# Parking every fourth round of segment sums in SBUF, and scattering those rounds after the edge loop

### Which function is being tuned?

```python
h = jnp.maximum(_layernorm(x, axis=-1), 0.0)
hr = jnp.einsum('nd,rdo->rno', h, weight)              # 8 relations
msg = hr[edge_type, src]
agg = jax.ops.segment_sum(msg, dst, num_segments=50000)
x = x + jax.nn.relu(agg + h @ self_loop_weight + bias)
# then: attention over the edges (ATT), two mean layers (SAGE0, SAGE1), a GCN layer (GCN)
```

### What was edited?

Every fourth round (r = 3, 7, ..., 47: 12 of 49) is "held". For a held round ScalarE copies the sums not into the two-deep buffer `psum_out` but into a place of its own in `parked`, and GpSimd skips the scatter in the loop. After the loop, ahead of `fetch_dst`, GpSimd scatters the 12 held rounds, and raises a count (`kept_landed`) as each has landed. SyncE no longer waits for all scatters: it waits for those of the loop, and each load of a group's sums in the node stage reads how many rounds it needs (`due_i`) and waits until the held ones among them are in. Two setup tiles move out of `parked` to make room; the index buffer `sidx` is used four deep.

```diff
+    KEEP = 4
+    KEPT_ROUNDS = ROUNDS // KEEP
+    KEPT_AT = TILES - KEPT_ROUNDS * TPR
...
+        kept_landed = Signal(sem("kept_landed"), KEEP, rounds_landed.credit + KEEP - 1)
+        held_out = [Signal(sem(f"held_out{b}"), 16 * TPR) for b in range(2)]
...
+        def held(r):
+            return r.mod(KEEP) == KEEP - 1
+        def messages_landed(eng, r):
+            if r.mod(2) == 0:
+                wait_landed(eng, scattered[0], scattered[0].before(r.div(2), 1))
+            else:
+                wait_landed(eng, scattered[1], scattered[1].before(r.div(KEEP), 1))
...
                 elif phase == REL:
                     sp.wait_ge(s_zero_sums, 16 * ZERO_COUNT)
                     sp.wait_ge(s_zero_tables, 16 * ZEROED_TABLES)
-                    for b in range(2):
-                        sp.wait_ge(scattered[b].sem, parity_first(1, b) * 16 * TPR)
-                elif phase == SAGE0:
+                    sp.wait_ge(scattered[0].sem, parity_first(1, 0) * 16 * TPR)
+                    sp.wait_ge(scattered[1].sem, parity_first(1, 1) * 16 * TPR)
                     sp.wait_ge(s_due, 1)
...
+                    if phase == REL:
+                        gate(sp)
+                        base = rounds_landed.credit
+                        due = sp.value_load(due_i[0:1, 0, at(g)], min_val=base, max_val=base + ROUNDS)
+                        sp.wait_ge(kept_landed.sem, due)
...
                 def scatter(r):
+                    if held(r):
+                        return
...
-                            out=sums[:, :], out_offset=bass.IndirectOffsetOnAxis(ap=sidx[:, b, j:j + 1], axis=0),
+                            out=sums[:, :], out_offset=bass.IndirectOffsetOnAxis(ap=sidx[:, r.mod(KEEP), j:j + 1], axis=0),
...
+                def held_landed(d):
+                    pool.wait_ge(held_out[d % 2].sem, held_out[d % 2].per * (d // 2 + 1))
+                    pool.sem_inc(kept_landed.sem, KEEP)
+                def scatter_held(d):
+                    r = KEEP * d + KEEP - 1
+                    pool.wait_ge(seg_out.sem, seg_out.credit + r + 1)
+                    gate(pool)
+                    for j in range(TPR):
+                        t = r * TPR + j
+                        pool.indirect_dma_start(
+                            out=sums[:, :], out_offset=bass.IndirectOffsetOnAxis(ap=last_i[:, t:t + 1], axis=0),
+                            in_=parked[:, KEPT_AT + d * TPR + j, :], in_offset=None,
+                            bounds_check=bound, oob_is_err=False).then_inc(held_out[d % 2].sem, 16)
...
                     run_steps(pool, [(gather, 0), (scatter, 5)], ROUNDS, GOT, behind=GOT)
+                    pool.wait_ge(s_tails, 1)
+                    pool.wait_ge(s_zero_sums, 16 * ZERO_COUNT)
+                    for d in range(KEPT_ROUNDS):
+                        scatter_held(d)
+                        if d > 0:
+                            held_landed(d - 1)
+                    held_landed(KEPT_ROUNDS - 1)
...
                 def take_sums(r):
                     b = r.mod(2)
-                    wait_landed(act, scattered[b], scattered[b].before(r.div(2), 1))
+                    if held(r):
+                        act.wait_ge(seg_done.sem, seg_done.after(r))
+                        cells = spans[:, bass.ds(r.div(KEEP).scaled(TPR * W, KEPT_AT * W), TPR * W)]
+                        nc.scalar.activation(cells.rearrange("p (j c) -> p j c", j=TPR)[:, :, 0:D],
+                                             bank[4 + b][:, :].rearrange("p (j d) -> p j d", j=TPR), ACT.Copy)\
+                            .then_inc(seg_out.sem, 1)
+                        return
+                    messages_landed(act, r)
...
                 def scatter_indices(r):
-                    b = r.mod(2)
-                    wait_landed(dve, scattered[b], scattered[b].before(r.div(2), 1, parity_first(seg_index(phase), b)))
-                    nc.vector.tensor_copy(sidx[:, b, :], last_i[:, bass.ds(r.scaled(TPR), TPR)])\
+                    if not held(r):
+                        messages_landed(dve, r)
+                    nc.vector.tensor_copy(sidx[:, r.mod(KEEP), :], last_i[:, bass.ds(r.scaled(TPR), TPR)])\
                         .then_inc(sidx_ready.sem, 1)
```

More of the change, by code:

```diff
@@ L215, in gnn_stack_kernel @@
         type_f = early(TILES)
-        low_i = early(2, TILES).bitcast(i32).rearrange("p (n t) -> p n t", n=2)
+        low_i = sb("low_i", [P, 2, TILES], i32)
         src_parts = sb("src_parts", [P, 2, TILES], bf16)
@@ L220, in gnn_stack_kernel @@
         edge_marks = sb("edge_marks", [P, 2, TILES], bf16)
-        shifts = early(2, P).rearrange("p (n e) -> p n e", n=2)
+        shifts = sb("shifts", [P, 2, P])
         src_i = sb("src_i", [P, TILES], i32)
@@ L252, in gnn_stack_kernel @@
         e_htm = early(2, NREL, TPR * P).rearrange("p (b r e) -> p b r e", b=2, r=NREL)
+        assert taken[0] <= KEPT_AT * W
         eq = sb("eq", [P, 2, TPR, 2, P])
@@ L367, in gnn_stack_kernel @@
         rounds_landed = Signal(sem("rounds_landed"), 1, 1)
+        kept_landed = Signal(sem("kept_landed"), KEEP, rounds_landed.credit + KEEP - 1)
+        s_tails = sem("s_tails")
+        held_out = [Signal(sem(f"held_out{b}"), 16 * TPR) for b in range(2)]
         parked_ready = Signal(sem("parked_ready"), 1)
@@ L384, in gnn_stack_kernel @@
         a_acc = Signal(sem("a_acc"), 64)
-        credited = [counts_ready, dst_parked, rounds_landed, h_ready, turned, ht_ready, htm_ready, y_ready, scanned, msg_ready, seg_done, seg_out,
+        credited = [counts_ready, dst_parked, rounds_landed, kept_landed, h_ready, turned, ht_ready, htm_ready, y_ready, scanned, msg_ready, seg_done, seg_out,
                     a_h, a_turned, a_ht, a_qkv, a_q, a_logit, a_exp, a_res, a_sum, a_out, a_eq]
@@ L434, in parity_first @@
         def parity_first(phase, b):
-            return phase * (ROUNDS // 2 + 1 - b)
+            return phase * (ROUNDS // 2 + 1 - b) - (KEPT_ROUNDS if phase > 0 and b == 1 else 0)
+        def held(r):
[5 more added lines that the diff above has]
+                wait_landed(eng, scattered[1], scattered[1].before(r.div(KEEP), 1))
         def seg_index(phase):
@@ L737, in _ @@
                                     base=-(P - 1), pattern=[[-1, P]], channel_multiplier=1).then_inc(s_const, 1)
+            nc.gpsimd.memset(parked[:, KEPT_AT:TILES, D:W], 0.0).then_inc(s_tails, 1)
             bound = pool.to_reg(N - 1)
```

### What did one profiled run look like?

The page is one execution under the profiler, slowest core; times in us unless marked ns, Lnnn a source line. Parts: engine busy times, 40 slices in busy tenths (PEclk is TensorE's granted clock), DMA queues, the critical chain, the costliest instruction groups (busy, mean ns, idle before and its releaser), DMA issues.

```text
span 3597.4 us, 67721 instructions
## 1 busy us (share of the span) xinstructions
PE 2416.2 (67%) x14044; PEld 1900.9 (53%) x14044; DVE 2471.1 (69%) x10828; ACT 1719.9 (48%) x4561; POOL 2620.2 (73%) x2966
## 2 busy tenths in 40 slices
PE   5888887888466666520038887656668785666888
PEld 3444445666355555520028865545556664556777
DVE  6777777999455554438866668873339887556898
ACT  2333325777354444421124458751116664555787
POOL 5777763666788888855567778867778893777885
PEclk9999998999777777765556679985569997656999
DMA  7355546888343343348842259972239996223998
GB/s 265 124 190 215 198 165 191 272 271 263 74 63 61 62 62 62 60 80 285 283 154 52 52 155 315 306 255 52 52 89 347 338 345 224 52 52 100 317 314 283
DMA packets 328238, 638.55 MB, mean 178 GB/s; under 512 B 61072, under 2 KB 89776, under 8 KB 321992
## 3 DMA queue, kind: packets, MB, share of 16 engines
q1 hardware_dynamic: 233406, 501.99, 42.1%
q0 software_dynamic: 90944, 133.85, 16.8%
q10 hardware_dynamic: 3786, 1.65, 0.2%
HBM read 371.35 MB, written 277.50 MB: 180 GB/s over the span
## 4 chain that ended last, share of the span: by engine, by line
POOL 23%; issue 13%; DMA 6%; DVE 6%; ACT 4%; PE 2%; SPq 1%; POOLq 0%; DVEq 0%; ACTq 0%
POOL sums L802 12%; POOL got L763 7%; POOL tidx L791 4%; DMA got<-rowsg,gidx 3%; DVE out_stats L1733 2%; DMA got<-rows,gidx 2%; ACT n_h L1069 2%; PE bank L1205 1%; DVE out_mv L1740 1%; ACT e_h L943 1%; ACT out_sd L1108 1%; PE bank L1321 1%; DVE e_stats L1515 0%; SPq L664 0%; DVE den L1825 0%
## 5 line engine op out<-in xcount | busy, mean ns | idle before, releaser
L763 POOL DMA_INDIRECT got<-rows,gidx x588 | 603.2, 1026 | 236.7 <-issue 166.6
L802 POOL DMA_INDIRECT sums<-parked,tidx x588 | 590.7, 1005 | 108.9 <-POOL tidx L791 92.7
L1069 ACT ACTIVATE n_h<-ring 128x128 f32<-128x128 f32 x1176 | 482.4, 482 | 51.2 <-DVE ring L1789 43.9
L1348 PE MATMUL bank<-ring,ident 128*128 128x128 f32 x2352 | 458.2, 277 | 0.0
L1215 PE MATMUL bank<-parked 128*128 128x512 f32 x784 | 376.0, 623 | 76.8 <-DVE parked L1607 73.8
L1205 PE MATMUL bank<-ident,e_h 128*128 128x128 f32 x588 | 138.0, 379 | 381.1 <-ACT e_h L943 379.9
L816 POOL DMA_INDIRECT attsums<-ring,sidx x196 | 312.8, 1596 | 79.4 <-issue 63.0
L1348 PEld LDWEIGHTS bank<-ring,ident 128*128 128x128 f32 x2352 | 360.8, 194 | 0.0
L1499 DVE COPY gidx<-src_i 128x4 int32 (+1 forms) x225 | 43.0, 191 | 452.9 <-DMA got<-rows,gidx 210.3
L1321 PE MATMUL bank<-ident,n_h 128*128 128x128 f32 x1176 | 197.2, 291 | 193.8 <-ACT n_h L1069 172.8
L1345 PE MATMUL bank<-w_t,n_ht 128*128 128x128 f32 x1568 | 280.4, 292 | 65.0 <-DMA ring<-sums 64.4
(11 more groups left out here) (192 smaller groups left out, 6687.2 us busy)
## 6 DMA issues: line engine op xcount, KB each, us to landing
ring<-sums SPq DMA_DIRECT2D x392, 264.0 KB
ring<-rows SPq DMA_DIRECT2D x343, 264.0 KB, 4.9
rows<-ring SPq DMA_DIRECT2D x294, 264.0 KB
ring<-attsums SPq DMA_DIRECT2D x98, 264.0 KB
rowsg<-ring SPq DMA_DIRECT2D x98, 264.0 KB
ring<-rowsg SPq DMA_DIRECT2D x98, 264.0 KB
sums<-parked SPq DMA_DIRECT2D x16, 1584.0 KB
attsums<-parked SPq DMA_DIRECT2D x16, 1584.0 KB
```

Source lines behind the costliest of these rows:

```text
L763: pool.indirect_dma_start(out=got[:, b, j, 0:width], out_offset=None, in_=table[:, :], in_offset=bass.IndirectOffsetOnAxis(ap=gidx[:, b, j ...
L802: pool.indirect_dma_start(out=sums[:, :], out_offset=bass.IndirectOffsetOnAxis(ap=tidx[:, t % 16:t % 16 + 1], axis=0), in_=parked[:, t, :] ...
L1069: last = nc.scalar.activation(n_h[:, b, k, :], x_data(phase, g)[:, k, :], ACT.Relu, bias=x_col(phase, g, k, COL_C), scale=x_col(phase, g, ...
L1348: last = nc.tensor.matmul(o, lhsT=ident[:, :], rhs=s_rows(phase, g)[:, k, 0:D], start=False, stop=(bias is None or k == K - 1))
```

### How long did it take before?

| what | value |
| --- | --- |
| time before, median of 3 runs | 3604.9 us (3600.96 to 3606.89) |
| the profiled execution: its own time, and its span | 3599.15 us, 3597.4 us |
| busy over the whole span: TensorE, VectorE, ScalarE, GpSimd | 67%, 69%, 48%, 73% |
| GpSimd's gathers of REL (line 763, from x): count, busy, idle before them | 196, 198.9 us, 73.2 us |
| GpSimd's scatters of REL (line 780): count, busy, idle before them | 196, 193.5 us, 86.7 us |
| GpSimd's fetches of destination rows (line 861): count, busy, idle before them | 196, 197.0 us, 139.8 us |
| DMA share, and VectorE's share, from 600 to 700 us (node stage of REL) | 0.90, 91.49% |
| TensorE, VectorE and ScalarE from 920 to 940 us | no instruction |

### What was predicted before the run?

GpSimd was taken to bound REL's edge stage, at 10.4 us a round. Edge stage -46, later first fetch +27, fetch slack -14 gave -33 us: 3572 us, range 3556 to 3594.

### Did it help?

The kernel needs nearly the same time, 0.35% less.

The changed kernel takes 3590.8 us (median of 7 runs, 3584.6 to 3596.4) against 3601.8 us for the kernel before: the ratio is 0.9965, with a 95% interval of 0.9956 to 0.9974. That is 11 us less, about a third of what was forecast. The profiled execution took 3595.1 us with a span of 3593.4 us, 4 us above the median; a second profile stands with the experiments.

What follows compares the result with a forecast made beforehand.

Steps and rivals of the forecast that it cites:

- some 20 us of slack before the last fetch: Node stage of REL, done by 912 us: with this slack, added loads of due counts and DMA traffic should not show.
- The edge stage's gain: Edge stage of REL: without the held rounds' scatters in the loop, it was to end about 46 us earlier.
- 57 us of GpSimd's time: Edge loop of REL: eleven held rounds before the last gather, 5.2 us each, saved if GpSimd went on setting the pace.
- TensorE's 8.7 us a round: Edge loop of REL: TensorE's own work per round, close to the 9.1 us average that GpSimd would then need.
- The return of the scatters: Behind the edge loop: 48 scatters, 62 us, about 4 us to land; first fetch 66 us after the edge stage, not 39.
- make up 14 us of it: Fetches after the edge stage: 49 rounds took 336 us, need 322 at least without waits, so 14 us come back.
- The strongest way to the other side: Edge loop: TensorE and VectorE already need nearly 10.4 us a round; about 3613 us. Chance given for slower: 0.07.

### Why was the prediction half right?

The prediction was 33 us faster; 11 to 13 us were measured. The 3590.8 us lie inside the range that was given, 3556 to 3594, but at its slow end, and that is the width of the range and not the sum. The direction and the path were right: GpSimd paced the edge loop, the loop became shorter, the parked scatters came back ahead of the fetches, and the attention layer begins when the fetches end. The sum went wrong in two terms, and the larger was a cost that was waved off.

**The main cause: the due loads.** Before it loads a group's sums, SyncE now loads from SBUF the number of rounds that the group needs. The prediction said that the node stage had some 20 us of slack before the last fetch, so that these added loads "should not show". They showed. Each group's load of sums now has a register load in front of it in SyncE's serial program, which puts 0.63 us between two issues (0.04 us before, 0.67 after). In the same program, behind it, come the store of an older group and the count that tells GpSimd that its rows are there. VectorE waited 35 us instead of 22 (600 to 860 us) for result slots not yet stored, the pace went from 3.43 to 3.71 us a group (3.66 in a second profile), and GpSimd's fetches waited for their rows. Put alone into the kernel before, the loads made it 22 us slower (ratio 1.0067); taken out of the change, with a count worked out in their place, they gave back 13 us (3594.8 to 3581.6 us).

The step that failed was to set the slack at the end of the stage against one late load, when the load is paid on each of 98 groups in the loop that paces the stage. That slack was only the lag of the last fetch behind the last store. There are 49 rounds of fetches for 98 groups, and 49 x 2 x 3.43 = 336 us is just what the fetches took before the change: they ran at the node stage's pace, and a slower pace makes them longer. With the loads alone, 49 x 2 x 3.64 gives 357 us, and 355 us were measured.

**The edge stage's gain was over-sized.** It was put at 46 us, as 57 us of GpSimd's time less something for TensorE and VectorE. Measured: 32 to 38 us in four profiles of that loop. The 57 us are eleven held rounds of 5.2 us said to lie before the last gather; only ten do (the scatters of the eleventh, round 43, stood right behind that gather), which is 52 us. TensorE's 8.7 us a round was well read: with no scatter in the loop the rounds ran at 8.8 us. But three rounds of four still cost GpSimd 10.4 us, and the fourth, with no scatter, lets it run ahead only as far as the next scatter, which waits for ScalarE's copy of sums. GpSimd's timeline in the changed kernel, the end of a skipped round and the scatter behind it:

```profile
331.45 1.00 POOL L788 DMA_INDIRECT got<-in_x_dram,gidx  x1 [0.31 <-issue]
332.76 1.00 POOL L788 DMA_INDIRECT got<-in_x_dram,gidx  x1 [0.30 <-issue]
336.93 1.01 POOL L807 DMA_INDIRECT sums<-psum_out,sidx  x1 [3.17 <-ACT psum_out L1031]
```

Such waits make 16.0 us from 120 to 480 us. Leaving out one scatter in each round instead of four in every fourth ended the gathers 45 us earlier, 10 us short of what GpSimd's arithmetic gives for it (55 us); the lump ended them 33 to 38 us earlier, 14 to 19 us short of its 52. So some 4 to 9 us are lost because the saving comes in lumps; where the other 10 us go is open.

**The return of the scatters was well sized.** The first fetch was forecast 66 us after the edge stage, 27 us later than before: 67 and 66 us were measured. That the fetches would make up 14 us of it was right as a mechanism: without the due loads they took 325 us instead of 336, and with them 336 and 332. So the return was forecast to cost 13 us. Counted from the end of the edge stage, the attention layer's first gather came after 376.5 us before the change; after 379.4 us with the shorter loop alone, neither scatters nor due loads behind it; after 392.8 us with the scatters back and the due count worked out instead of loaded; and after 404.5 and 400.0 us in the changed kernel. By these profiles the return costs 13 to 16 us, and the due loads 7 to 12 us more. The edge stage's 33 and 36 us, less the 28 and 24 us that the stages behind it are longer, are the 5 and 12 us that the attention layer began earlier.

In the kernel's time, the loop alone, with nothing given back, was worth 32 us (one run beside one run); with the scatters back but the due count worked out, 25 us by its ratio to the kernel before (0.9931); with the due loads, 11 to 13 us.

The strongest way to the other side, that TensorE and VectorE already needed nearly 10.4 us a round, was wrong: 8.8 us were enough.

### What carries over to other kernels?

When a change adds an instruction to a queue that issues transfers in order, ask what stands behind it in that queue, and multiply by the turns of the loop; slack at the end of a stage does not cover a cost that is paid on each turn. Where the wait can be worked out from the loop's index, a bound that is a little too careful can be cheaper than an exact count that must be loaded: here by 13 us. Work taken off the engine that paces a pipeline is better taken evenly from each turn; in a lump, the engine runs ahead and then waits for the next one, which cost some 4 to 9 us of 52 here.

### What did the runs show of the hardware?

The register load was dearer than its row looks: 0.27 us (median of 98) by itself, 0.63 us in the gap between two issues with the register work around it. The Trainium skill, on its page "DMA: Bandwidth & Descriptors", section "Latency and other measured facts", gives about 600 ns as the floor of a `tensor_load`. Here the instruction's own row is below that in the node stage of REL (262 ns at least), while the same kind of load in the later node stages has a median of 684 ns (minimum/median/maximum in the row); the measured rows decide.

```profile
L688 SPq TENSOR_LOAD <-due_i x294: 262/684/1222, 1840.6 to 3579.1; - x147
```

An indirect DMA's row ends long before its data are there. In the changed loop one round's last gather had ended at 328.54 us, and VectorE could go on with the round's data only at 332.78 us:

```profile
327.55 0.99 POOL L788 DMA_INDIRECT got<-in_x_dram,gidx  x1 [0.30 <-issue]
```

```profile
332.78 0.18 DVE L1555 COPY gidx<-src_i 128x4 int32 x1 [3.86 <-DMA got<-in_x_dram,gidx]
```

The Trainium skill says on its page "Perfetto Trace Analysis", section "DMA Instruction — SWDGE (GPSIMD)", that the profiler's end of such an instruction is when the last DSP has finished making descriptors and not when the data have moved; these 4.2 us agree with it.
